# Last mixture: router logits taken from the normalized input, and each chunk's input and gates prepared a step earlier

**Profiler page.** The page is one execution under the profiler, slowest core; times in us unless marked ns, Lnnn a source line. Parts: engine busy times, 40 slices in busy tenths (PEclk is TensorE's granted clock), DMA queues, the critical chain, the costliest instruction groups (busy, mean ns, idle before and its releaser), DMA issues. The chain is left out here.

```text
span 2014.9 us, 42070 instructions
## 1 busy us (share of the span) xinstructions
PE 1829.9 (91%) x14576; PEld 1324.8 (66%) x14576; DVE 1343.9 (67%) x3749; ACT 1320.6 (66%) x2556; POOL 917.6 (46%) x1146
## 2 busy tenths in 40 slices
PE   6999999699999269935999969999999999999998
PEld 3555555366666158822666647888888888888886
DVE  3787777446776357745877636677777777777775
ACT  2666666335555168822666637888888888888886
POOL 3667444144676700037776414543454345433432
PEclk9999999779999579965889969999999999999999
DMA  4443210000000157721010012211321122111222
GB/s 124 143 137 128 91 71 31 23 1 2 13 19 22 37 197 246 245 70 34 25 29 18 2 37 71 64 43 43 64 64 43 43 64 64 43 43 43 53 53 63
DMA packets 148386, 131.22 MB, mean 65 GB/s; under 512 B 79313, under 2 KB 105297, under 8 KB 145233
## 3 DMA queue, kind: packets, MB, share of 16 engines
q1 hardware_dynamic: 144080, 120.14, 20.3%
q0 software_dynamic: 4096, 8.40, 1.4%
HBM read 88.91 MB, written 39.62 MB: 64 GB/s over the span
## 5 line engine op out<-in xcount | busy, mean ns | idle before, releaser
L1565 DVE TENSOR_TENSOR m_hp<-m_psR,m_hp 128x512 fp32r<-128x512 f32 x512 | 345.4, 686 | 177.2 <-ACT m_psR L1466 175.3
L1465 ACT ACTIVATE m_hp<-m_psR,m_b1f 128x512 fp32r<-128x512 f32 x512 | 355.0, 693 | 139.9 <-PE m_psR L1692 130.3
L1466 ACT ACTIVATE m_psR<-m_psR,m_b1f 128x512 f32<-128x512 f32 x512 | 337.6, 659 | 0.0
L563 ACT ACTIVATE xa_E<-xa_psB 120x512 f32<-120x512 f32 x384 | 208.5, 595 | 160.9 <-PE xa_psB L984 160.9
L684 DVE TENSOR_REDUCE xa_M<-xa_psA 128x4 f32<-128x480 f32 x384 | 234.0, 650 | 96.2 <-PE xa_psA L945 93.0
L1376 POOL TENSOR_TENSOR m_yT<-m_yT,m_yg 128x512 f32<-128x512 f32 x96 | 124.1, 1293 | 318.9 <-DVE m_yg L1578 318.9
L945 PE MATMUL xa_psA<-xa_Kbd,xa_QK 32*128 32x480 f32 x768 | 234.5, 659 | 16.7 <-DVE xa_M L684 8.9
L975 PE MATMUL xa_psB<-xa_Qbd,xa_QK 32*120 32x512 f32 x768 | 230.2, 663 | 0.0
L1690 PE MATMUL m_psR<-m_xe,m_ws 128*128 128x512 f32 x512 | 211.8, 414 | 3.2 <-DVE m_hp L1565 2.9
L1692 PE MATMUL m_psR<-m_xe,m_ws 128*128 128x512 f32 x512 | 203.9, 398 | 0.0
L1691 PE MATMUL m_psR<-m_xe,m_ws 128*128 128x512 f32 x512 | 202.4, 395 | 0.0
(11 more groups left out here) (280 smaller groups left out, 4243.1 us busy)
## 6 DMA issues: line engine op xcount, KB each, us to landing
m_gs<-m_gd SPq DMA_DIRECT2D x128, 256.0 KB, 3.7
m_ws<-parts SPq DMA_DIRECT2D x23, 1028.0 KB, 6.1
rows<-xa_blank SPq DMA_DIRECT2D x71, 256.0 KB
parts<-xa_parts SPq DMA_DIRECT2D x16, 512.0 KB, 2.9
m_raw<-in_m_w SPq DMA_DIRECT2D x32, 256.0 KB, 4.2
m_xin<-rows SPq DMA_DIRECT2D x23, 256.0 KB, 2.8
rows<-m_yr SPq DMA_DIRECT2D x23, 256.0 KB, 2.5
xa_raw<-in_m_w SPq DMA_DIRECT2D x16, 256.0 KB, 3.6
```

Of the source, the lines that this page charges most:

```text
L563: nc.scalar.activation(E[0:S, 2 * (rnd % 2) + a, :], psB[0:S, a, :], ACT.Exp).then_inc(e_ready, 1)
L1465: nc.scalar.activation(hp[:, g % 2, HI, f, :], psR[:, f, :], GELU, bias=bias)
L1466: nc.scalar.activation(psR[:, f, :], psR[:, f, :], GELU, bias=bias).then_inc(h_ready, 1)
L1565: nc.vector.tensor_tensor(hp[:, g % 2, LO, f, :], psR[:, f, :], hp[:, g % 2, HI, f, :], ALU.subtract).then_inc(hlo_ready, 1)
```

**Old kernel.**

| | us |
|---|---|
| time, median of 3 runs (range) | 2012.13 (2010.63 to 2013.52) |
| the profiled execution | 2016.66 |
| its span | 2014.9 |
| PE busy in the span | 1829.9 (91%) |
| DVE, ACT, POOL busy | 1343.9, 1320.6, 917.6 |
| the last stack, by its first and last instructions | about 1189.6 to the end, 825 |

**Computes.**

```python
L, E, H, F, K = (4, 4, 128, 512, 2)
def _moe_layer(x, rw, rb, g, b, w1, b1, w2, b2):
    logits = jnp.einsum('bsh,he->bse', x, rw) + rb
    probs = jax.nn.softmax(logits, axis=-1)
    vals, idx = jax.lax.top_k(probs, K)
    vals = vals / vals.sum(axis=-1, keepdims=True)
    mu = x.mean(axis=-1, keepdims=True)
    xc = x - mu
    xhat = xc * jax.lax.rsqrt((xc * xc).mean(axis=-1, keepdims=True) + EPS)
    xe = xhat[None] * g[:, None, None, :] + b[:, None, None, :]
    h = jax.nn.gelu(jnp.einsum('ebsh,ehf->ebsf', xe, w1) + b1[:, None, None, :], approximate=False)
    y = jnp.einsum('ebsf,efh->ebsh', h, w2) + b2[:, None, None, :]
    expert_out = x[None] + y
    comb = jnp.einsum('bsk,bske->bse', vals, jax.nn.one_hot(idx, E, dtype=x.dtype))
    return jnp.einsum('bse,ebsh->bsh', comb, expert_out)
for l in range(L):
    x = _moe_layer(x, router_w[l], router_b[l], ln_g[l], ln_b[l], w1[l], b1[l], w2[l], b2[l])
```

**Patch.** The logits are no longer computed from a transposed copy of the raw input, but from the transposed normalized input (xT is now a copy of psZ), as full * sigma + mean * cs + rb, with sigma = (variance + eps) * rstd and cs the column sums of the router weights, made once by one matmul with a matrix of ones. The four transposes of the raw input for each chunk (head_x on PE) go. DVE has five small operations for the logits of a chunk instead of one. The order in a chunk changes: the transposes of the normalized input for chunk k+2 follow step 3 of chunk k; ACT copies them twice (xT and the high part) in step 0 of chunk k+1; the logits follow step 0, where head_x was; top-2 choice, tanh and gates come one step earlier. The bias of the next layer's experts goes through psH instead of psZ, and PE waits for its reader (b1_ready) ahead of the logits instead of ahead of back. At the start, chunk 1 is normalized ahead of the gates of chunk 0, and its transposes follow step 0, after a wait for the third bias.

```diff
@@ -1152,8 +1152,8 @@
...
     GELU = ACT.Gelu_apprx_tanh if post else ACT.Gelu
-    AT = (dict(xT=1, logits=2, pick=3, tanh=4, weigh=5) if post else
-          dict(xT=1, logits=1, pick=2, tanh=3, weigh=3))
+    AT = dict(input=0, logits=0, pick=1, tanh=2, weigh=2)
...
@@ -1264,6 +1270,10 @@
...
             return 0 < n < K
+        def due(n, e, what):
+            return head(n) and e == AT[what] + (n == 1)
@@ -1410,6 +1420,7 @@
...
                 normalize(0)
+            normalize(1)
             pool.wait_ge(c_in, 16 * n_c)
@@ -1421,10 +1432,10 @@
...
                         add_expert(g - 2)
-                    if e == 0 and not post and head(n):
-                        normalize(n)
-                    if e == AT["weigh"] and head(n):
+                    if due(n, e, "weigh"):
                         route_weigh(n)
+                    if e == 2 and head(n + 1):
+                        normalize(n + 1)
                     if prepares(k) and e >= 2:
@@ -1437,12 +1448,9 @@
...
             def head_x(n):
-                act.wait_ge(x_transposed, n + 1)
+                act.wait_ge(xh_transposed, n + 1)
                 after(act, logits_full, n)
-                nc.scalar.activation(xT[:, :], psH[:, :], ACT.Copy).then_inc(xT_ready, 1)
-                if post:
-                    act.wait_ge(x_transposed, n + 1)
-                    high_part(n, psH)
+                nc.scalar.activation(xT[:, :], psZ[:, :], ACT.Copy).then_inc(xT_ready, 1)
@@ -1466,8 +1474,7 @@
...
             head_x(0)
-            if not post:
-                head_xh(0)
+            head_xh(0)
             act.wait_ge(c_in, 16 * n_c)
@@ -1482,13 +1489,13 @@
...
                         head_tanh(0)
-                    if e == 3 and head(n) and not post:
-                        head_xh(n)
-                    if e == AT["tanh"] and head(n):
+                    if due(n, e, "input"):
+                        head_x(n)
+                    if due(n, e, "tanh"):
                         head_tanh(n)
                     gelus(g, 1)
-                    if e == AT["xT"] and head(n):
-                        head_x(n)
+                    if due(n, e, "input"):
+                        head_xh(n)
                     gelus(g, 2)
@@ -1541,10 +1548,15 @@
...
                 else:
-                    l = layer(n)
-                    nc.vector.tensor_tensor(lg[:, :, :], full,
-                                            rb[:, l * E:l * E + E].unsqueeze(1).to_broadcast([P, CB, E]),
-                                            ALU.add).then_inc(lg_ready, 1)
+                    mine_l = slice(E * layer(n), E * layer(n) + E)
+                    dve.wait_ge(xh_ready, n + 1)
+                    link(nc.vector.tensor_tensor(sigma[:, :], veps[:, :], rstd[:, :], ALU.mult))
+                    link(nc.vector.tensor_tensor(lm[:, :, :], mv[:, :, 0:1].to_broadcast([P, CB, E]), row(cs[:, mine_l]),
+                                                 ALU.mult))
+                    link(nc.vector.tensor_tensor(lm[:, :, :], lm[:, :, :], row(rb[:, mine_l]), ALU.add))
+                    link(nc.vector.tensor_tensor(lg[:, :, :], full, col(sigma[:, :]), ALU.mult))
+                    nc.vector.tensor_tensor(lg[:, :, :], lg[:, :, :], lm[:, :, :], ALU.add).then_inc(lg_ready, 1)
@@ -1602,14 +1614,17 @@
...
-            if not post:
-                head_stats(0)
+            head_stats(0)
+            nc.vector.memset(ones[:, :], 1.0).then_inc(ones_ready, 1)
             dve.wait_ge(c_in, 16 * n_c)
...
             head_low(0)
+            dve.wait_ge(cs_full, 1)
+            nc.vector.tensor_copy(cs[:, :], psH[:, 0:L * E]).then_inc(cs_ready, 1)
             head_logits(0)
+            head_stats(1)
             route_pick(0)
@@ -1625,19 +1640,19 @@
...
                         head_low(n)
-                    if e == AT["pick"] and head(n):
+                    if due(n, e, "pick"):
                         head_logits(n)
...
                     hidden_low(g, 1)
-                    if e == 3 and head(n) and not post:
-                        head_low(n)
-                    if e == 0 and head(n) and not post:
-                        head_stats(n)
+                    if e == 2 and head(n + 1):
+                        head_stats(n + 1)
                     if e == 3 and post and k > 0:
                         finish_norm(k - 1)
+                    if due(n, e, "input"):
+                        head_low(n)
                     hidden_low(g, 2)
                     if e == 0 and k > 0 and prepares(k - 1):
-                        whole_bias(folded(k - 1) - 1, psZ)
+                        whole_bias(folded(k - 1) - 1, psH)
                     hidden_low(g, 3)
@@ -1652,16 +1667,17 @@
...
         def _(pe):
-            def head_x(n):
-                after(pe, lg_ready, n)
-                for j in range(CB):
-                    mm = nc.tensor.transpose(psH[:, P * j:P * j + P], H[:, CB * (n % NCH) + j, :], ident[:, :])
-                mm.then_inc(x_transposed, 1)
+            def sums():
+                pe.wait_ge(ones_ready, 1)
+                nc.tensor.matmul(psH[:, 0:L * E], ones[:, :], rw[:, :], start=True, stop=True).then_inc(cs_full, 1)
+                pe.wait_ge(cs_ready, 1)
...
                 pe.wait_ge(xT_ready, n + 1)
+                after(pe, lg_ready, n)
                 if post:
@@ -1672,7 +1688,7 @@
...
                 pe.wait_ge(xh_ready, n + 1)
-                after(pe, z_read, n - 1)
+                after(pe, z_read, n - 2)
                 for j in range(CB):
@@ -1721,24 +1737,22 @@
...
                 pe.wait_ge(y_summed, (k + 1) * (E - 1))
-                if not post:
-                    n = min(k + 1, K - 1)
-                    pe.wait_ge(xhi_ready, n + 1)
-                    pe.wait_ge(xlo_ready, n + 1)
-                    pe.wait_ge(b1_ready, folded(k))
+                n = min(k + 2, K - 1)
+                pe.wait_ge(xT_ready, n + 1)
+                pe.wait_ge(xhi_ready, n + 1)
+                pe.wait_ge(xlo_ready, n + 1)
                 after(pe, z_read, k)
...
-            head_x(0)
-            if not post:
-                head_xh(0)
+            head_xh(0)
             pe.wait_ge(c_in, 16 * n_c)
...
                 pe.wait_ge(b1_ready, 1)
+            sums()
             head_logits(0)
@@ -1749,21 +1763,25 @@
...
                     step(g)
-                    if not post and g in (0, 1):
+                    if g in (0, 1):
+                        pe.wait_ge(xT_ready, g + 1)
+                        pe.wait_ge(xhi_ready, g + 1)
+                        pe.wait_ge(xlo_ready, g + 1)
                         bias_fold(g + 2, psZ)
-                    if e == 2 and head(n) and not post:
-                        pe.wait_ge(b1_ready, E)
-                        head_xh(n)
-                    if e == 0 and head(n):
-                        head_x(n)
-                    if e == AT["logits"] and head(n):
+                    if g == 0 and head(1):
+                        pe.wait_ge(b1_ready, 3)
+                        head_xh(1)
+                    if due(n, e, "logits"):
+                        if k > 0:
+                            pe.wait_ge(b1_ready, folded(k - 1))
                         head_logits(n)
...
                     if e == 3 and prepares(k):
-                        pe.wait_ge(xlo_ready, n + 1)
-                        pe.wait_ge(xhi_ready, n + 1)
-                        bias_fold(folded(k) - 1, psZ)
+                        bias_fold(folded(k) - 1, psH)
+                    if e == 3 and head(k + 2):
+                        head_xh(k + 2)
             step(G)
```

More of the change, by code:

```diff
@@ L1210, in mixture @@
             rb = sb("rb", [P, L * E])
+            ones = sb("ones", [P, P])
+            cs = sb("cs", [P, L * E])
+            sigma = sb("sigma", [P, CB])
+            lm = sb("lm", [P, CB, E])
             wt = sb("wt", [P, FT * P])
@@ L1227, in mixture @@
         xh_ready = sem("xh_ready")
-        x_transposed = sem("x_transposed")
         xT_ready = sem("xT_ready")
+        ones_ready = sem("ones_ready")
+        cs_full = sem("cs_full")
+        cs_ready = sem("cs_ready")
         logits_full = sem("logits_full")
```

**Predicted.** PE was taken to bound the kernel, busy throughout 1300 to 1900 us. The terms -10.9 + 9.6 + 2 gave +0.7 us, rounded down a little to a forecast of 2011.5 us, between 2002 and 2018.

**After the run.** Change in run time: +0.20%.

The changed kernel takes 2014.6 us in the median of 19 runs, the kernel before 2010.45 us in 19 runs beside it: a ratio of 1.0020, 95% interval 1.0013 to 1.0028. It is slower, by 4.2 us (2.6 to 5.6 by the interval). A later comparison on another occasion gave 2014.96 against 2010.51 us, ratio 1.0023 (1.0013 to 1.0033).

What follows compares the result with a forecast made beforehand.

Steps and rivals of the forecast that it cites:

- Four transposes of the raw input removed: On PE in chunks 1 to 31: each removed set frees 0.35 us before the next matmul, 10.9 us in all.
- The wait for the bias ahead of the logits: In 12 chunks with a bias, PE stalls some 0.8 us for DVE's folded bias ahead of the logits: 9.6 us.
- Added DVE operations and earlier gates hidden: Four more small DVE operations a chunk and earlier gates should cost PE nothing, as DVE is busy some 72%.
- The start of the stack, forecast +2 us: At the start, PE's wait for the third bias delays step 1; after stalls are given back, 2 us remain.
- The delay of step 1: At the start, step 1 on PE begins some 7 us later, waiting for the third bias behind added operations.
- most is given back, since the old stalls go: At the start, most of some 7 us returns as PE's idle times of 1.88 and 2.00 us and slow matmuls go.
- The direction: Whole kernel: chances of 0.32 for faster, 0.46 for within 0.2% and 0.22 for slower.
- The strongest way to the other side: In chunks with a bias, DVE writes it in time, PE never stalls between steps; kernel ends near 2003 us.

**Why the prediction was right about the steady stack and wrong about the sum.**

The main cause: the change shortens every chunk, but it puts PE behind DVE's bias in 12 chunks and makes the start of the stack longer, and together that is more than it saves. With the bias added earlier in those chunks, and nothing else altered, the changed kernel took 2004.77 us against 2011.63 for the kernel before beside it; as changed it took 2014.6 against 2010.45. That one wait is the difference between a gain of 0.3% and a loss of 0.2%.

A second profile of each kernel was taken, as the first one of the kernel before was of a long execution. The start of the stack is here the time from the first statistics of DVE to the end of the first step 0 of chunk 1; the terms below come from the start and from the rest, up to the last transposes.

By terms:

- **Four transposes of the raw input removed, forecast -10.9 us (0.35 us each set): right, a little small.** A chunk without a bias takes 24.02 us, before 24.42. From the end of the start to the last transposes the kernel with the bias added earlier needs 753.6 us, the one before 765.8 (second profile): -12.3 us.
- **The wait for the bias ahead of the logits, forecast 0.8 us in 12 chunks, 9.6 us: right in place, cause and size.** A chunk with a bias takes 25.69 us, and 24.89 with the bias added earlier; the stretch is 9.2 us shorter. ACT's two copies in step 0 delay the third GELU, DVE's third low part waits for it, and the bias stood behind that. Of the list of waits only 0.52 us a chunk can be read; 0.8 is what the chunk lengthens by.
- **Added DVE operations and earlier gates hidden: right from chunk 1 on, wrong at the start.** In the steady chunks PE waits for no low part, and DVE's wait for gates falls from 9.7 us to 1.5 us, which gave nothing, as PE doesn't wait for DVE there. At the start PE waits 1.1 us for the first logits and not 0.3.
- **The start of the stack, forecast +2 us: this is the term that was mis-sized.** It is 54.4 us in the second profiles against 49.4, +5.0; against the first profile of the kernel before, +3.7. The delay of step 1 was forecast at about 7 us and was 7.6 (7.9 against the first profile): the first step 0 starts at 15.5 and not 13.9 us, behind the column sums and the longer logits, and the wait for the third bias adds 4.17 us. The failed step is "most is given back, since the old stalls go": of the 7.6 us only 2.6 came back (of the 7.9, 4.3). The old stalls did go, but they were 4.1 us in all in the second profile (1.66, 1.01 and 1.44) and 4.4 in the first, so even whole they are little more than half of the delay. Against them stand six matmuls of step 1 that PE ran at half speed behind its wait, 0.20 us more each, which the forecast did not count.
- **Removing the new wait for the third bias does not help by itself.** With the third bias added earlier, and nothing else altered, the kernel still took 2014.03 us: PE then stood 2.35 and 0.99 us behind DVE, which waited 6.5 us for the gates of chunk 0. With the gates ahead as well, the start was 52.9 us, 1.5 us less than in the changed kernel, although 24 matmuls in it ran at half speed and not 16. What the remaining 3.5 us are is only read from the traces: the later step 0, the added DVE operations that follow the gates, and the clock.
- **The direction: wrong.** With the measured terms the sum is -12.3 + 9.2 + 5.0 = +1.9 us, or +0.6 with the start taken against the first profile; the two stacks of the second profiles differ by 1.7 us. The forecast sum of +0.7 us was nearer to this than its terms were, because two errors (-10.9 for -12.3, +2 for +5.0) partly cancel: that is luck. It was then rounded down because the price of the wait looked weakest, and that term was the good one. The measured 4.2 us (2014.6 - 2010.45) lie inside the range of 2002 to 2018 us, but the forecast leaned a little to faster and gave slower the smallest chance. Some 2 us of the measured difference, half of it, are in no stage that the four profiles can separate, since the stages ahead vary by that much; this stays open.
- **The strongest way to the other side, "DVE writes the bias in time, near 2003 us":** it didn't come by itself, but it was priced well: made to happen, it gave 2004.77 us.

**What to carry to other kernels.**

When work moves one step earlier, list for each wait what its producer still has in front of it in its own queue: here one small addition stood behind a GELU that the same change had delayed, and moving it ahead of three large operations in its queue turned the loss into a gain. Price the start of a stage as several paths side by side (weights, biases, gates, and the queue that sends them) and ask which is next when the first is cured, before giving stalls back. A gain in each of 31 chunks is easy to read off a trace, and a few waits that are paid once or twelve times can outweigh it. Slow matmuls or a stall in one profile are not yet a cost: ask whether the next wait would have ended at the same moment without them.

**What the runs showed of the hardware.**

Small DVE operations seem to be held up by POOL. In the changed kernel, at the start, two of the operations of the top-2 choice took 0.95 and 0.88 us where their median is 0.17, and both ended within 0.04 us of an operation of POOL on large tiles. DVE, then POOL:

```profile
1204.17 0.95 DVE L1570 TENSOR_TENSOR m_t<-m_t,m_rank 128x16 f32<-128x16 f32 x1
...
1205.37 0.88 DVE L1572 TENSOR_TENSOR m_k<-m_t,m_r 128x16 f32<-128x16 f32 x1
```

```profile
1204.05 1.04 POOL L1367 TENSOR_TENSOR m_z<-H,m_mv 128x512 f32<-128x512 f32 x1
1205.17 1.04 POOL L1368 TENSOR_TENSOR m_z<-m_z,m_rstd 128x512 f32<-128x512 f32 x1
```

With the normalization of chunk 1 behind the gates, so that it no longer ran beside them, none of these operations took over 0.18 us. The two long ones add 1.5 us to DVE's way to the second bias, which the changed kernel has at 21.3 us of the stack and the kernel before at 17.2. That the one engine held the other is inferred from this; no run measured it alone.

The half clock at the start doesn't stay in its place. In the first profile of the kernel before, 7 of the large matmuls of step 0 and 3 of step 3 follow each other in 0.40 to 0.43 us, in the second 9 of step 0 and none of step 3, where they follow in 0.23. In step 3 the slow ones cost nothing: from the first matmul of that step to the one behind the next wait for DVE it took 3.06 us in the first profile and 3.07 in the second, as that wait was 0.50 us and not 1.44. The Trainium skill says in "TensorE: Matmul & The Clock Gate", Part 1, that how many slow matmuls a kernel shows varies from run to run; the two traces agree, with 10 and 9 at different places.

In the second profile of the kernel before, the gates of a chunk (8 KB, written with a non-contiguous last dimension) took 11.1 us from issue to landing in the median, and each of the 256 KB copies that are read back 3.7 us. The Trainium skill, "DMA: Bandwidth & Descriptors", in its rules for kernel authors, says that a last dimension that isn't contiguous costs a descriptor for each element, which fits this transfer; the runs here show only its duration.
